# A two-layer graph kernel: the first chunk as one load behind a contiguous block of x, finer lo parts for ten chunks, 13 warming products

### What does this kernel compute?

```python
def _L0_gnn_ref(x, d_list, U, Vt, weight, filt, bias):      # U = Vt = adj
    xw = x @ weight
    Vxw = Vt @ xw
    scale = jnp.sum(d_list * filt * d_list, axis=0)
    out = U @ (scale[:, None] * Vxw)
    return out + bias

def _L1_gnn_ref(X, A, W_in, W_out):
    X_in = _message(X, A, W_in)        # A / its row sums @ X @ W
    X_out = _message(X, A.T, W_out)
    return X_in + X_out

x = _layernorm(x + _L0_gnn_ref(x, L0_gnn_d_list, adj, adj, L0_gnn_weight, L0_gnn_filt, L0_gnn_bias), axis=-1)
x = _layernorm(x + _L1_gnn_ref(x, adj, L1_gnn_W_in, L1_gnn_W_out), axis=-1)
```

### What was edited?

x is laid out in memory by blocks of 512 rows, so that a block is 256 KB in one piece; a partition's part of it is 2 KB as it was. Chunk 0 is loaded whole, by the queue that loads x and all other chunks. `lo` is made in four parts instead of two for chunks 1 to 9. TensorE runs 13 warming products instead of 16.

```diff
-WARM = 16
+WARM = 13

-    parts = [TPB if n == 0 else 2 if n < LEAD * NB else 1 for n in range(N4)]
+    parts = [TPB if n < 10 else 2 if n < LEAD * NB else 1 for n in range(N4)]

-        landings[slot] += 16 if n else 0
+        landings[slot] += 16

-        def load_half(queue, h):
-            J, I = chunks[0]
-            at = slice(2 * h, 2 * h + 2)
-            queue.dma_start(raw[0][:, at], adjT_b[J, I, :, at]).then_inc(s_piece[h], 16)

             def load_x(b):
-                sp.dma_start(rows[:, block_of(b)], x_t[:, block_of(b)]).then_inc(s_x[b], 16)
+                sp.dma_start(rows[:, block_of(b)], x_b[b]).then_inc(s_x[b], 16)
...
-                if n == 0:
-                    load_half(sp, 0)
-                else:
-                    load(n)
+                load(n)
...
-                if n:
-                    act.wait_ge(s_raw[slot], landed[n])
+                act.wait_ge(s_raw[slot], landed[n])
...
-                        if n == 0:
-                            act.wait_ge(s_piece[t // 2], 16)
...
-            load_half(nc.scalar, 1)

-        "x_t": x.reshape(NT, P, F).transpose(1, 0, 2),
+        "x_b": x.reshape(NB, TPB, P, F).transpose(0, 2, 1, 3),
```

More of the change, by code:

```diff
@@ L18, with graph_kernel @@
 LINE = 4 * BLK
-WARM = 16
+WARM = 13
 LEAD = 4
-def graph_kernel(nc, x_t, adj_b, adjT_b, coef_t, W0, bias, W_in, W_out, ident_d, out):
+def graph_kernel(nc, x_b, adj_b, adjT_b, coef_t, W0, bias, W_in, W_out, ident_d, out):
     NB = adj_b.shape[0]
@@ L218, in graph_kernel @@
         s_small = sem("small_loaded")
-        s_piece = [sem(f"first_chunk_half_loaded{h}") for h in range(2)]
         s_raw = [sem(f"raw_loaded{r}") for r in range(RING)]
```

### What does the profiler show before the change?

How to read it: one execution, slowest core, us unless ns; L and a number is a source line. 1 busy time by engine, 2 the same in 40 slices (tenths; PEclk the granted TensorE clock), 3 DMA queues, 4 the chain that set the end, 5 groups by cost and what they waited for, 6 DMA issues and landing times.

```text
span 736.4 us, 9157 instructions
## 1 busy us (share of the span) xinstructions
PE 726.6 (99%) x3296; PEld 601.4 (82%) x3296; DVE 581.4 (79%) x723; ACT 511.4 (69%) x1304; POOL 18.6 (3%) x15
## 2 busy tenths in 40 slices
PE   8999999999999999999999999999999999999996
PEld 5788888888888888888888888888888888888885
DVE  5898987563735478888786778997898988999996
ACT  5888985744726364666474547998989888877872
POOL 1122300000000000000000000000000000000000
PEclk9999999999999999999999999999999999999999
DMA  8999995565545446777656459999989999999991
GB/s 341 426 425 422 427 406 198 191 220 216 191 163 193 149 168 229 261 267 271 219 181 249 157 216 389 382 384 387 369 327 384 369 360 379 391 373 357 356 363 31
DMA packets 35532, 217.02 MB, mean 295 GB/s; under 512 B 3616, under 2 KB 8480, under 8 KB 9760
## 3 DMA queue, kind: packets, MB, share of 16 engines
q1 hardware_dynamic: 35072, 215.79, 77.1%
q10 hardware_dynamic: 416, 0.66, 0.3%
HBM read 214.34 MB, written 2.10 MB: 294 GB/s over the span
## 4 chain that ended last, share of the span: by engine, by line
PE 96%; DMA 2%; DVE 1%; SPq 0%; ACT 0%; issue 0%; DVEq 0%
PE accA L688 14%; PE accA L678 14%; PE accA L683 14%; PE accB L678 12%; PE accB L683 12%; PE accB L688 12%; PE accC L688 6%; PE accC L678 6%; PE accC L683 6%; PE nat L711 3%; DMA raw<-in_adjT_b 2%; DVE lo L457 0%; PE nat L718 0%; SPq L283 0%; SPq L286 0%; ACT hi L332 0%
## 5 line engine op out<-in xcount | busy, mean ns | idle before, releaser
L457 DVE TENSOR_TENSOR lo<-raw,hi 128x2048 fp32r<-128x2048 f32 (+2 forms) x236 | 463.7, 1989 | 102.0 <-ACT hi L326 90.2
L326 ACT ACTIVATE hi<-raw 128x512 fp32r<-128x512 f32 x512 | 315.6, 623 | 76.5 <-DMA raw<-in_adjT_b 48.3
L678 PE MATMUL accA<-hi,x_hi 128*128 128x512 f32 x448 | 175.6, 392 | 2.2 <-ACT hi L332 2.2
L683 PE MATMUL accA<-hi,x_lo 128*128 128x512 f32 x448 | 174.4, 389 | 0.0
L688 PE MATMUL accA<-lo,x_hi 128*128 128x512 f32 x448 | 120.6, 390 | 0.0
L678 PEld LDWEIGHTS accA<-hi,x_hi 128*128 128x128 f32 x448 | 84.1, 188 | 19.8 <-DVE x_lo L465 2.6
L678 PE MATMUL accB<-hi,v_hi 128*128 128x512 f32 x256 | 100.1, 391 | 0.0
L683 PE MATMUL accB<-hi,v_lo 128*128 128x512 f32 x256 | 99.6, 389 | 0.0
L688 PEld LDWEIGHTS accA<-lo,x_hi 128*128 128x128 f32 x448 | 83.9, 188 | 18.2 <-DVE lo L457 0.8
L683 PEld LDWEIGHTS accA<-hi,x_lo 128*128 128x128 f32 x448 | 84.1, 188 | 17.0
L326 ACT ACTIVATION_READ_ACCUMULATOR hi<-raw 128x1 f32 x512 | 97.7, 191 | 0.0
(11 more groups left out here) (81 smaller groups left out, 467.8 us busy)
## 6 DMA issues: line engine op xcount, KB each, us to landing
raw<-in_adjT_b SPq DMA_DIRECT2D x137, 1024.0 KB, 6.3
raw<-in_adj_b SPq DMA_DIRECT2D x64, 1024.0 KB, 6.6
rows<-in_x_t SPq DMA_DIRECT2D x8, 256.0 KB, 10.7
out<-rows SPq DMA_DIRECT2D x7, 256.0 KB, 7.7
raw<-in_adjT_b ACTq DMA_DIRECT2D x1, 512.0 KB, 5.8
raw<-in_adjT_b SPq DMA_DIRECT2D x1, 512.0 KB, 6.6
out<-rows SPq DMA_DIRECT2D x1, 128.0 KB, 1.8
out<-rows ACTq DMA_DIRECT2D x1, 128.0 KB, 1.8
```

The source lines that it names most:

```text
L326: nc.scalar.activation(hi[slot][:, t], raw[slot][:, t], ACT.Copy, accum_out=to[:, TPB * K + t, C:C + 1]).then_inc(s_hi, 1)
L457: nc.vector.tensor_tensor(lo[slot][:, at], raw[slot][:, at], hi[slot][:, at], ALU.subtract).then_inc(s_lo, 1)
L678: nc.tensor.matmul(acc, r_hi[:, TPB * K + t], h[:, t], start=(first and t == 0), stop=False)
L683: nc.tensor.matmul(acc, r_lo[:, TPB * K + t], h[:, t], start=False, stop=False)
```

### How long did it take before?

| what | value |
|---|---|
| median of the runs | 738.47 us |
| the profiled execution's own time | 738.25 us |
| its span in the trace | 736.4 us |
| TensorE matmuls busy | 726.6 us, 99% |
| VectorE busy | 581.4 us, 79% |
| ScalarE busy | 511.4 us, 69% |
| mean DMA rate over the span | 294 GB/s |
| granted TensorE clock | 0.999 |

### What was predicted before the run?

The prediction took TensorE, 99% busy and gapless from about 20 us, as the bound, so only the first 20 us could pay; 0.6 + 0.5 = 1.1 us off 738.47 us gave 737.4 us, range 736.4 to 738.7 us.

### Did it help?

Run time stayed within half a per cent, down by 0.21%.

The changed kernel takes 736.96 us, the median of 16 runs (736.76 to 737.55), against 738.47 us before (16 runs, 738.24 to 738.99). The ratio is 0.9979 with a 95% interval of 0.9972 to 0.9986, which is 1.5 us or 0.20% faster, just on the border between the forecast's two likeliest cases. The profiled execution took 737.02 us with a span of 735.2 us, and its granted clock is 0.999.

What follows compares the result with a forecast made beforehand.

Steps and rivals of the forecast that it cites:

- the forecast's two likeliest cases: Whole kernel's time against before: within 0.2%, chance 0.59, and faster by over 0.2%, chance 0.33.
- What is won in the first 20 us is carried to the end: TensorE: its products follow without a gap from about 20 us, so gains before then should last to the end.
- Chunk 0 lands 0.6 us sooner: Front loads: chunk 0 as one load, 8 KB per partition, goes nearer full rate and lands 0.6 us earlier (0 to 1).
- lo by tiles wins 0.5 us: lo products of chunks 1 and 3: tiles remove 0.69 us of waiting, counted as 0.5 us.
- The shorter warming costs nothing: TensorE before the first product: fewer warming products cost nothing, as it already idles 2.16 us after warming.
- The way in which the time could have been slower: TensorE's start: idle grows to 2.8 us, clock falls, 2 us net cost, 740.5 us; slower by over 0.2%, chance 0.08.

### Why the time came out inside the range and the terms did not

The forecast was 737.4 us, a gain of 1.1 us, and 736.96 us was measured, a gain of 1.5 us. The main cause is that the loads at the front move 0.53 MB more in the first 6 us (1.55 MB against 1.02 MB). The DMA engines are busy without a break from there on, so chunk 9 and those after it land about 1.2 us sooner. In the changed kernel chunk 11 is the last of the first chunks for which TensorE waits: its first copy starts at 36.49 us instead of 37.68 us, and TensorE runs 1.22 us ahead from there to the last product. The profiled executions differ by 1.23 us and the medians by 1.5 us. With the new loads alone and `lo` in halves as before the kernel takes 736.99 us.

**What is won in the first 20 us is carried to the end.** This held in part. The lead was 2.02 us at 20 us, and 0.8 us of it was given back between there and 43 us; only then was the rest carried to the end unchanged. TensorE in the kernel before also was not without a gap from 20 us on: it waited 0.19 us in the lo products of chunk 8 at 33 us.

**Chunk 0 lands 0.6 us sooner.** The direction was right, and the size was too small by half. The copy of chunk 0 started 1.58 us sooner in the profile, and what reached the end was 1.2 us there, 1.5 us in the medians. The reason was right in part. The DMA engines were indeed 84% busy at only 217 GB/s at 2.5 us, but over 1.5 to 3 us they were busy for only 51% of the time, at 130 GB/s, where after the change they were busy for 99%, at 257 GB/s. Nor are larger packets much cheaper by the byte: chunk 0 took the engines 3.1 us in its 256 packets of 4 KB before and 2.8 us in 128 packets of 8 KB after. Summed over the stretches from 1.5 to 6 us, the engines were without a packet for about 0.9 us before and 0.2 us after (0.2 to 0.6 us in the four kernels with these loads). So a good part of the 1.25 us of lead comes from engines that had no packet, and not from the size of the pieces.

I also credited the wrong share of it. I put it all on 4 KB against 8 KB per partition in chunk 0, and wrote that x "lands earlier too, which wins nothing alone", without giving its layout any effect. With x strided again and nothing else undone the kernel took 738.06 us, and with the halves of chunk 0 back and x contiguous 738.05 us. Each loses 1.1 us of the gain, so either alone brings about 0.56 us and the two together 1.6 us, against a kernel before at 738.62 us on that chip. In the trace with x strided again 0.7 us of the loss does not come from the start: while block 1 of x was under way, at 10.5 to 12 us, the DMA engines moved 208 GB/s where they moved 430 GB/s with the contiguous block. The same strided block went at the full rate in the kernel before (444 GB/s from 12 to 15 us), so the layout does not cost this in every kernel.

The Trainium skill, "DMA: Bandwidth & Descriptors", section "Issuing engines are not separate DMA queues", says that transfers started from several engines share the same 16 DMA engines and that this only saves the time to issue them. The traces agree: with chunk 0 in halves on two queues and x contiguous, 161 GB/s were moved from 1.5 to 3 us, and with one load on one queue 257 GB/s (228 to 257 GB/s in the four kernels that have it). Giving up the second queue together with the 4 KB pieces won 1.1 us. Which of the two, the queue or the piece size, carries that 1.1 us was not separated.

**lo by tiles wins 0.5 us.** This step failed. The 0.69 us of waits at chunks 1 and 3 was read rightly, and tiles take most of them away, but the term is worth nothing: `lo` by tiles alone, in the kernel before, took 738.47 us against 738.50 us. I had allowed that TensorE would meet chunk 8 or 9 before its data and took off 0.2 us for it, where all of it should have come off; I did not follow the stage to chunk 11. There the kernel before had only 0.17 us to spare between the third lo product and the second half of `lo`, and that half is ready at a time that the landing sets: two copies and two halves, 3.95 us in all from the first copy's start to the product. Whatever TensorE has won above the chunk's own lead is given back at that chunk. In the changed kernel TensorE came to it with about 1.8 us of lead and left with 1.22 us. With `lo` by tiles up to chunk 12 instead, that wait went and the kernel took 736.67 us, 1.83 us below the kernel before on its chip; which is 0.2 to 0.3 us more than the kernels with the same loads gain. So tiles seem to pay a little where they reach the chunk that holds TensorE back, though the intervals overlap.

**Sum.** One term was half of what it should have been or less and the other should have been zero. That 0.6 + 0.5 came within 0.4 us of the measured gain is luck: the errors had opposite signs.

**The shorter warming costs nothing.** It held: 16 products instead of 13 gave 736.96 us, the same. The way in which the time could have been slower, the clock falling in a longer idle time, did not come about, and its condition never arose: the idle time ahead of the first product was not longer but shorter, 0.37 us against 2.16 us in the profiles, since chunk 0 landed sooner and since nearly all 13 warming products went at the slow pace. The first real products follow each other 0.23 us apart, the full pace.

What stays open: why one strided block left the DMA engines without packets and others did not, and whether the second queue or the smaller pieces leave them without work at the start. That the two changes of the loads bring more together (1.6 us) than the sum of each alone (2 x 0.56 us) is mostly explained by the 0.7 us lost at block 1 with x strided, if the other executions are like the one that has a trace.

### What carries over to other kernels?

When a stream of loads is the limit of the first chunks, measure the bytes that have moved by a fixed time, not the start of the first product: the lead in bytes is what survives, if nothing slows the stream later. With x strided again the lead was 1.1 us at 6 us, 0.4 us at 12 us and 0.32 us at the end, so take that time behind the last load that is unlike the others. Before counting a wait that a change removes, follow the stage to the last chunk at which the consumer still meets its data with almost nothing to spare; a gain that exceeds the lead of that chunk's landing is given back there. A small strided load between large ones can cost the stream time (0.7 us once, nothing in other blocks), so their layout deserves a look of its own.

### What did the runs show of the hardware?

- The clock column of the stretches reads 1.00 from the first one on, yet the warming products start at half the pace. The trace's own records of the granted clock begin later, at 4.43 us in the kernel before, at 6.17 us in the changed one and between 4.85 and 7.22 us in the six others, and the column shows 1.00 where there is no record. The pace turns at these times: in the kernel before the warming products went at 0.43 us each until 4.5 us and then at 0.21 us, which are 512 columns at 1.2 and at 2.4 GHz. In the changed kernel the first twelve started 0.43 us apart and the last ended at 6.61 us. In three more of the kernels the fast pace came near 5, 5 and 6 us.

The weight loads of the changed kernel's warming, start by start, show the slow pace that the clock's column does not:

```profile
4.58 0.15 PEld L742 LDWEIGHTS accB<-warm 128*128 128x128 bf16 x1 [0.28 <-issue]
5.00 0.15 PEld L742 LDWEIGHTS accB<-warm 128*128 128x128 bf16 x1 [0.28 <-issue]
5.43 0.15 PEld L742 LDWEIGHTS accB<-warm 128*128 128x128 bf16 x1 [0.28 <-issue]
5.86 0.15 PEld L742 LDWEIGHTS accB<-warm 128*128 128x128 bf16 x1 [0.28 <-issue]
```

- The landing of the first chunk varies by 0.7 us under the same loads (first copy at 6.21, 6.21, 6.23 and 6.92 us in the four kernels that have them), while the copies of chunk 11 start within 0.32 us of one another.
- By the trace's record of every packet, a 2 KB packet took 0.084 us of a DMA engine, a 4 KB packet 0.159 us and an 8 KB packet 0.309 us (medians of the first 7.5 us of the kernel before). At these times 16 busy engines would move 390, 412 and 424 GB/s, an estimate that leaves the size of the pieces little to explain. On average they took longer at the start, 0.15, 0.19 and 0.33 us. Chunk 0 took 3.1 us of 16 engines in 256 packets of 4 KB in the kernel before and 2.8 us in 128 packets of 8 KB in the changed one, which is 0.3 us, beside the 1.1 us that its halves cost.
